# Value product with the probabilities stationary, division by the softmax sum after it

## The diff under test

The value product took the values as the stationary operand (32 columns) and moved the transposed probabilities; now each 112x112 block of the transposed probabilities, high and low, is stationary and the 32 value columns move. Its result has the queries on partitions, so `acc` does too, and the transposes and the copy behind the stage are gone. The probabilities are no longer multiplied by the reciprocal of their sum; the accumulating step multiplies by it, once for each of the unit's two blocks of queries.

```diff
@@ -701,11 +701,10 @@
         prob = sb("prob2", [TS, UNITS, 3 * TS])
         keys_of = lambda qt: slice(qt * TS, (2 * qt + 1) * TS)
         probT = sb("probT", [TS, 2, 2, 3, TS], F32R)
-        acc = sb("acc", [2 * R, T])
+        acc = sb("acc", [TS, NT, 2 * R])
         low = sb("low2", [TS, UNITS, 2])
         total = sb("total2", [TS, UNITS, 2])
         rinv = sb("rinv2", [TS, UNITS, 2])
-        sums = prob[:].rearrange("p u k -> p (u k)")[:, 0:NT * 2 * R].rearrange("p (t n) -> p t n", n=2 * R)
         ps_p = [pb("ps_k", [P, 512]), pb("ps_q", [P, 512])]
         ps_s = [pb("ps_s0", [P, 512]), pb("ps_s1", [P, 512])]
         ps_t = [pb("ps_pt0", [P, 512]), pb("ps_pt1", [P, 512])]
@@ -713,10 +712,10 @@
         zz_in = keep["zz_in"]
         vb_in = [sem("vb_in0"), sem("vb_in1")]
         proj_done, qk_hi, qk_lo = (sem(n) for n in ("proj_done", "qk_hi", "qk_lo"))
-        s_done, low_ready, exp_done, rinv_ready, prob_ready = (sem(n) for n in ("s_done", "low_ready2", "exp_done2", "rinv_ready2", "prob_ready"))
+        s_done, low_ready, exp_done, rinv_ready = (sem(n) for n in ("s_done", "low_ready2", "exp_done2", "rinv_ready2"))
         pt_done, pt_hi, pt_lo, pv_done, o_added, acc_zero = (sem(n) for n in ("pt_done", "pt_hi", "pt_lo", "pv_done", "o_added", "acc_zero"))
         k_zero = sem("k_zero")
-        sums_done, sums_ready, attn_ready = sem("sums_done"), sem("sums_ready"), sem("attn_ready")
+        attn_ready = sem("attn_ready")
         nc.clear_and_free_semaphores(keep["spent"])
         passed = keep["passed"]
         block = ctx.enter_context(nc.Block())
@@ -829,7 +828,7 @@
                     last.then_inc(s_done, 1)
                 t, _ = at(PT)
                 if t is not None:
-                    wait(pe, prob_ready, t.count * 2)
+                    wait(pe, exp_done, t.count * 2)
                     wait(pe, pt_lo, t.count - 2)
                     for n, (qt, kt) in enumerate(((0, 0), (1, 0), (1, 1))):
                         last = nc.tensor.transpose(ps_t[t.u % 2][0:TS, n * TS:(n + 1) * TS],
@@ -840,21 +839,15 @@
                     wait(pe, pt_lo, v.count)
                     if v.x == 0:
                         wait(pe, vb_in[vpar], (v.pair - vpar) * 8 + 16)
-                    if v.head == 0:
-                        wait(pe, o_added, v.pair * 8 + (v.x // 2 - 1))
-                    for n, (kt, b) in enumerate(((0, 0), (1, 0), (1, 1), (0, 1))):
-                        last = nc.tensor.matmul(ps_o[v.bi][0:2 * R, kt * TS:S],
-                                                vb[:, vpar, v.blk * BT + v.bi * 2 + kt, v.head, :],
-                                                probT[:, v.u % 2, b, 2 * kt:kt + 2, :],
-                                                start=(v.head == 0 and n == 0), stop=(v.head == 1 and n == 3))
+                    wait(pe, o_added, (v.count - 2) * 2)
+                    for qt, blocks in enumerate((((0, 0),), ((1, 0), (2, 1)))):
+                        for block_of, kt in blocks:
+                            for b in range(2):
+                                last = nc.tensor.matmul(ps_o[v.u % 2][0:TS, qt * 2 * R:(qt + 1) * 2 * R], probT[:, v.u % 2, b, block_of, :],
+                                                        vb[:, vpar, v.blk * BT + v.bi * 2 + kt, v.head, :],
+                                                        start=(kt == 0 and b == 0), stop=(kt == qt and b == 1))
                     last.then_inc(pv_done, 1)
             schedule(pe, quarter)
-
-            pe.wait_ge(o_added, 8 * HP)
-            for t in range(NT):
-                last = nc.tensor.transpose(ps_s[0][0:TS, t * 2 * R:(t + 1) * 2 * R], acc[:, t * TS:(t + 1) * TS],
-                                           keep["ident"][0:2 * R, 0:2 * R])
-            last.then_inc(sums_done, 1)
 
         @block.scalar
         def _(act):
@@ -935,18 +928,18 @@
                                             probT[:, t.u % 2, 0].rearrange("p b t -> p (b t)").bitcast(F32),
                                             ALU.subtract).then_inc(pt_lo, 1)
                 v, _ = at(PV)
-                if v is not None and v.head == 1:
+                if v is not None:
                     wait(dve, pv_done, v.count)
                     wait(dve, acc_zero, 1)
-                    cols = slice((v.blk * BT + v.bi * 2) * TS, (v.blk * BT + v.bi * 2 + 2) * TS)
-                    nc.vector.tensor_tensor(acc[:, cols], ps_o[v.bi][0:2 * R, 0:S], acc[:, cols], ALU.add).then_inc(o_added, 1)
+                    wait(dve, rinv_ready, v.count)
+                    wait(dve, o_added, (v.count - 1) * 2)
+                    for qt in range(2):
+                        to = acc[:, v.blk * BT + v.bi * 2 + qt, :]
+                        nc.vector.scalar_tensor_tensor(out=to, in0=ps_o[v.u % 2][0:TS, qt * 2 * R:(qt + 1) * 2 * R],
+                                                       scalar=rinv[:, v.u, qt:qt + 1], in1=to, op0=ALU.mult, op1=ALU.add).then_inc(o_added, 1)
                 if s is not None:
                     wait(dve, exp_done, s.count * 2)
                     nc.vector.reciprocal(rinv[:, s.u], total[:, s.u]).then_inc(rinv_ready, 1)
-                    wait(dve, rinv_ready, s.count)
-                    for qt in range(2):
-                        nc.vector.tensor_scalar(prob[:, s.u, keys_of(qt)], prob[:, s.u, keys_of(qt)], rinv[:, s.u, qt:qt + 1],
-                                                None, ALU.mult).then_inc(prob_ready, 1)
                 if pair is not None and x in (4, 6):
                     split_low(pair + 1, 1 - ppar, (x - 4) // 2)
 
@@ -955,10 +948,8 @@
             nc.vector.memset(acc[:], 0.0).then_inc(acc_zero, 1)
             schedule(dve, quarter)
 
-            dve.wait_ge(sums_done, 1)
-            nc.vector.tensor_copy(sums, ps_s[0][0:TS, :].rearrange("p (t n) -> p t n", n=2 * R)).then_inc(sums_ready, 1)
-            dve.wait_ge(sums_ready, 1)
-            nc.vector.tensor_tensor(keep["attn_a"], sums[:, :, 0:R], sums[:, :, R:2 * R], ALU.add).then_inc(attn_ready, 1)
+            dve.wait_ge(o_added, 2 * 16 * HP)
+            nc.vector.tensor_tensor(keep["attn_a"], acc[:, :, 0:R], acc[:, :, R:2 * R], ALU.add).then_inc(attn_ready, 1)
 
 
 def ffn(nc, dram, keep, weights, zh):
```

## What the kernel has to compute

```python
x = x + cross(layernorm(x), ctx, mask)
z = layernorm(x)
q, k, v = heads(rmsnorm(z, ln1_w) @ Wq.T), heads(... @ Wk.T), heads(... @ Wv.T)
scores = where(causal, einsum('bqhd,bkhd->bhqk', q, k) / 8, min)
attn = einsum('bhqk,bkhd->bqhd', softmax(scores), v).reshape(b, s, d) @ Wo.T
mod = 0.1 * tanh(attn @ A)                  # A: 1024 x 16
h = rmsnorm(z, ln2_w)
x = x + z + (silu(h @ W_in.T + mod * (h @ A) @ B) * (h @ W_up.T)) @ W_down.T
```

## Baseline

| what | value |
|---|---|
| time, median of 3 runs | 2751.94 us (2747.82 to 2753.39) |
| the profiled execution's own time | 2750.37 us |
| its span | 2748.4 us |
| TensorE matmul busy (PE) | 2608.9 us, 95% |
| TensorE weight load busy (PEld) | 2307.2 us, 84% |
| VectorE busy (DVE) | 1846.3 us, 67% |
| ScalarE busy (ACT) | 1050.9 us, 38% |
| value product, first to last start | 470.7 to 918.1 us |

### Its profile

How to read it: one execution, slowest core, us unless ns; L and a number is a source line. 1 busy time by engine, 2 the same in 40 slices (tenths; PEclk the granted TensorE clock), 3 DMA queues, 4 the chain that set the end, 5 groups by cost and what they waited for, 6 DMA issues and landing times.

```text
span 2748.4 us, 41623 instructions
## 1 busy us (share of the span) xinstructions
PE 2608.9 (95%) x13344; PEld 2307.2 (84%) x13344; DVE 1846.3 (67%) x3480; ACT 1050.9 (38%) x2036; POOL 713.0 (26%) x511
## 2 busy tenths in 40 slices
PE   6999997999999589999999999988999999999998
PEld 3888887998989478888888888867888888888887
DVE  4877764777767866666665666577666666666656
ACT  3655553665656332322232223323232323222321
POOL 0011012000000533232323242334332333333231
PEclk8999998999999799999999999999999999999999
DMA  7877779000010021121112111134111111111122
GB/s 247 252 241 244 237 220 298 23 24 24 24 45 2 20 109 63 55 69 47 64 52 69 59 58 53 64 134 178 63 55 67 50 62 54 69 47 62 54 69 77
DMA packets 90796, 254.49 MB, mean 93 GB/s; under 512 B 9334, under 2 KB 33878, under 8 KB 90686
## 3 DMA queue, kind: packets, MB, share of 16 engines
q1 hardware_dynamic: 85054, 227.44, 25.0%
q0 software_dynamic: 5632, 25.69, 2.7%
HBM read 218.98 MB, written 34.12 MB: 92 GB/s over the span
## 4 chain that ended last, share of the span: by engine, by line
PE 60%; DVE 3%; DMA 1%; POOL 1%; issue 1%; ACT 0%; SPq 0%; POOLq 0%; DVEq 0%
PE ps_d L1228 22%; PE ps_w L1209 10%; PE ps_z L1209 10%; PE ps_x L1209 9%; PE ps_y L1209 9%; DVE tz L1453 1%; DMA w_raw<-in_w_up 1%; DVE w L1359 0%; DMA z_first<-zT_dram 0%; PE ps_y L1217 0%; PE ps_w L1217 0%; POOL gate L1167 0%; DMA w_raw<-in_w_in 0%; DVE z_first L1453 0%; DVE out_acc L1400 0%
## 5 line engine op out<-in xcount | busy, mean ns | idle before, releaser
L1228 PE MATMUL ps_d<-wd,hid 128*128 128x512 f32 x2688 | 623.4, 393 | 16.8 <-DVE out_acc L1400 9.2
L1228 PEld LDWEIGHTS ps_d<-wd,hid 128*128 128x128 f32 x2688 | 509.2, 190 | 124.7 <-DVE out_acc L1400 10.1
L1143 POOL TENSOR_TENSOR w_raw<-w_raw,ln 128x1024 f32<-128x1024 f32 x128 | 241.1, 1904 | 827.9 <-DMA w_raw<-in_w_up 489.3
L1400 DVE TENSOR_TENSOR out_acc<-ps_d,out_acc 128x512 f32<-128x512 f32 x448 | 307.8, 688 | 167.4 <-PE ps_d L1228 163.5
L1271 ACT ACTIVATE wd<-wd_raw 128x1024 fp32r<-128x1024 f32 x64 | 67.9, 1062 | 565.4 <-PE ps_d L1228 467.7
L1359 DVE TENSOR_TENSOR w<-w_raw,w 128x512 fp32r<-128x512 f32 x257 | 203.8, 794 | 19.9 <-ACT w L1266 19.7
L1266 ACT ACTIVATE w<-w_raw 128x512 fp32r<-128x512 f32 x257 | 157.0, 623 | 128.8 <-POOL w_raw L1143 102.2
L1286 ACT ACTIVATE gate<-gate 128x448 f32<-128x448 f32 x128 | 73.9, 577 | 265.5 <-DVE gate L1371 265.5
L1153 POOL TENSOR_TENSOR w_raw<-w_raw,s_tmp 128x512 f32<-128x512 f32 x65 | 86.2, 1327 | 285.6 <-DVE w L1359 284.8
L431 PE MATMUL ps_s<-z_first 128*112 128x376 f32 x768 | 141.7, 341 | 5.4 <-DVE low L589 3.1
L461 PE MATMUL ps_r<-z_last,pT 128*112 128x512 f32 (+1 forms) x576 | 142.1, 406 | 1.8 <-DVE pT L575 1.8
(11 more groups left out here) (209 smaller groups left out, 5112.6 us busy)
## 6 DMA issues: line engine op xcount, KB each, us to landing
w_raw<-in_w_in SPq DMA_DIRECT2D x66, 512.0 KB, 4.2
w_raw<-in_w_up SPq DMA_DIRECT2D x64, 512.0 KB, 4.4
wd_raw<-in_w_down SPq DMA_DIRECT2D x64, 512.0 KB, 5.2
ctT_raw<-in_ctxT SPq DMA_DIRECT2D x64, 375.0 KB, 7.0
ctx_raw<-in_ctx SPq DMA_DIRECT2D x40, 512.0 KB, 7.6
zT_dram<-z_last POOLq DMA_DIRECT2D x16, 896.0 KB, 5.4
z_first<-zT_dram SPq DMA_DIRECT2D x16, 896.0 KB, 11.4
xa<-in_x SPq DMA_DIRECT2D x16, 448.0 KB, 8.1
```

Of the source, the lines that this page charges most:

```text
L1143: nc.gpsimd.tensor_tensor(raw[:, i], raw[:, i], keep["ln2"][:].unsqueeze(2).to_broadcast([P, DC, P]), ALU.mult).then_inc(weights.scaled, 1)
L1228: last = nc.tensor.matmul(ps_d[(2 * k + at) % 4][:], hid[:, g, u, j * P:(j + 1) * P], wd[:, g, v, h * 512:(h + 1) * 512], start=(g == 0 an ...
L1400: nc.vector.tensor_tensor(part, ps_d[(2 * k + at) % 4][:], part, ALU.add).then_inc(added, 1)
```

## Measured

Run time went up by 0.66%.

The changed kernel takes 2770.09 us, median of 5 runs (2766.68 to 2774.1); the kernel before, run beside it, 2753.39 us (2747.82 to 2755.59). The ratio is 1.0066, 95% interval 1.0052 to 1.008: slower by 0.7%, some 17 us. The profiled execution has a span of 2769.6 us for 2748.4 before.

A forecast was written before the change was run, and what follows sets the result against it. TensorE was taken to bound the self-attention stage, so its part of a quarter and the waits at the stage's end count. The terms +7 -3 -2 -2.4 us sum to about nothing: 2750 us, range 2738 to 2770.

The forecast's parts named there:

- the three ways: Whole kernel's time: faster by over 0.2% at 0.35, within 0.2% at 0.33, slower at 0.32.
- the pace of weight loads on TensorE: Self-attention value product: loads set its time, 0.06 us apiece, six 0.36 us; with the projection's load, about +7 us.
- From below: Bound on load pace from 16 transposes at the stage's end: 0.106 us apiece at half clock, 0.05 at full.
- from above: Bound on load pace from six transposes with 128-column loads and 112 moved columns: 0.085 us apiece.
- The next projection's first load: Behind the value product: no longer hidden by a long matmul, some 0.03 us more a quarter.
- The waits for VectorE: Steady part of self-attention, where the value product starts just behind VectorE: estimated 3 us back.
- The stage's end: Self-attention's end: drain wait goes, 2 us; 16 transposes and the copy out of PSUM go, 2.4 us.
- the strongest way to the other side: Value product: load and short matmul cost 0.085 us or more a pair; 128 quarters lose +27 us, about 2771 us.

## Afterwards

### Why the prediction was wrong

The forecast was 2750 us, 2738 to 2770, with about equal chances for the three ways. The kernel takes 2770.09 us and is slower by 0.7%.

The main cause is the pace of weight loads on TensorE, and that is the step that failed. The prediction had the right mechanism (six short matmuls go at the pace of their 112-column loads, not of their 32 columns) and the wrong size: 0.06 us a pair of load and matmul, 0.36 us for six. A pair takes 0.098 us, six take 0.59 us, where the four long matmuls before held TensorE for 0.376 us in the median. That the loads set it is shown by two runs of the changed kernel: with 64 moved columns instead of 32 six pairs still took 0.59 us and the kernel 2770.06 us; with 56 loaded columns instead of 112 (which leaves out half of the attention sums) five of the six pairs came every 0.052 us, and the kernel took 2740.1 us, 0.9976 of the kernel before instead of 1.0066. Loaded columns are also the rows of the result, and the two were not told apart.

The size was read from the wrong neighbours, and by the length of their stretches. From below the prediction took 16 transposes at the stage's end, 112 loaded and 32 moved columns, 1.70 us at half clock, 0.106 us apiece, and halved that for full clock; from above six transposes of the cross-attention, 0.51 us, 0.085 us apiece. By their starts the 16 are 0.093 us apart (the 1.70 us hold the whole length of the last one, 0.276 us). The six are 0.095 to 0.099 us apart, and only the step to the matmul behind them is short, 0.028 us; so 0.085 us was no bound from above. Nor is theirs the pace of a load: they load 128 columns, the transposes of the self-attention 112, both move 112, and both start 0.095 us or a little more apart.

That a pair goes with the clock is right: the changed kernel's own value product takes 0.098 us a pair at full clock and, in the drain behind the last projection, 0.187 us at half clock. TensorE's timeline there, and the stretch around it with its granted clock in the last column but two:

```profile
937.16 1.28 PE L846 MATMUL ps_o<-vb,probT 112*112 112x32 f32 x6
938.29 0.81 PE L834 MATMUL ps_pt<-ident,prob 112*112 112x112 f32 x3
```

```profile
935.00:938.00 3.00, 3.00 (x19) 3.00 (x18) 1.88 (x10) 1.85 (x8) 0.00 (x0) 0.50 0.00 0
```

From 937.16 to 938.29 it is 1.13 us for six, at granted clock 0.50. But a pair in a transpose does not have the pace of a pair in a product. With the last eight of the 16 transposes turned into plain fp32r matmuls of the same shape, at the same clock, the fp32 transposes came every 0.093 us and the matmuls every 0.187 us; turned into fp32r transposes they came every 0.113 us. So it is the mode more than the number type; a product on fp32 operands was not run. The number of rows is not the reason: with 32 rows instead of 112 in the value product, the pairs between the first and the last still came every 0.098 us.

The Trainium skill, "TensorE: Matmul & The Clock Gate", section "LDWEIGHTS (loading the stationary operand)", has a load take its columns divided by 1.2, in ns, whatever the rows: by estimate 93 ns for 112 columns and 47 ns for 56. The measured 0.098 and 0.052 us at full clock are near that, and the run with 32 rows agrees. At half clock the product's 0.187 us is twice that figure and the fp32 transposes' 0.093 us equals it, so there the measurement decides: a product's pace follows the clock.

The kernel before held a nearer neighbour, its scores: four fp32r matmuls with 112-column loads. By their starts they take 0.05, 0.10, 0.15 and 0.10 us, 0.406 us a quarter in the median or 0.10 us each on average. The second moves 112 columns and takes 0.10 us; in the old value product, with 32-column loads, matmuls of 112 columns took 0.05 us. That this is the pace of the loads fits, but no run changed the scores.

The next projection's first load, no longer hidden, was put at 0.03 us. The projection takes 0.07 us more, 2.526 us in the median for 2.454: by single starts its second matmul began 0.288 us after its first, where it had been 0.215 us. The two together were put at 0.06 us a quarter, +7 us over 128 quarters (7.7 by that product); they make 0.283 us a quarter, +34 us over the 120 quarters that have a projection.

The waits for VectorE were put at 3 us back, and more came. What the 120 quarters took beyond their median fell by 11.2 us, from 18.0 to 6.8 us. Of that 5.0 us came in ordinary quarters (4.6 us before, nothing after). The other 6.2 us came at the two turns of the loop over pairs of heads, which the prediction did not have: 13.47 us before, 7.23 us after. TensorE and the granted clock (last column but two) at the first turn before the change:

```profile
669.43 1.30 PE L811 MATMUL ps_k<-z_first,w 128*128 128x448 f32 x4 [1.84 <-DVE q_stack L917]
672.36 3.35 PE L811 MATMUL ps_k<-z_first,w 128*128 128x448 f32 x8 [1.63 <-issue]
```

```profile
670.10:676.90 6.80, 5.17 (x18) 4.18 (x18) 0.57 (x3) 0.00 (x0) 0.00 (x0) 0.50 0.03 7
```

and after it:

```profile
683.63 4.14 PE L810 MATMUL ps_k<-z_first,w 128*128 128x448 f32 x12 [1.92 <-issue]
```

```profile
684.50:687.90 3.40, 3.40 (x12) 2.97 (x11) 0.00 (x0) 0.00 (x0) 0.00 (x0) 0.50 0.02 7
```

Before the change TensorE stands idle twice at a turn and then has half clock (1.2 GHz) for 6.8 us; after it, once and for 3.4 us. The second turn shows the same. The profile shows nothing that TensorE waits for in the second of the two gaps, so why it went is open.

Moving the division was not needed for either return: with the division back in its old place, VectorE busy 74.78 us in 100 instead of 60.89, it was 5.2 us at the turns and 1.0 us in the other quarters, and the kernel took 2768.92 us, 1.0079 of the kernel before, an interval that overlaps with the change's. In the run with 56 loaded columns, whose quarter is nearly as short as before (3.504 us for 3.458) and whose division is moved, it was 5.6 and 1.8 us; in both runs the clock fell at one of the two turns only. So in ordinary quarters either takes most of the wait, a longer quarter of TensorE or less work for VectorE; in the changed kernel both are there, and the second buys nothing more that the time shows. Each of these figures is from one profile. That the longer quarter simply gives VectorE the time it lacked fits these runs and was only argued.

The stage's end was put at 4.4 us back, drain and the transposes with their copy; 2.8 us came, from 17.69 to 14.89 us. How much comes depends on when the granted clock falls. The stretch at half clock at the stage's end before the change:

```profile
915.90:921.40 5.50, 3.73 (x27) 2.95 (x27) 2.15 (x6) 0.45 (x1) 0.00 (x0) 0.50 0.00 0
```

and after it:

```profile
933.60:942.00 8.40, 7.76 (x43) 7.54 (x42) 5.47 (x27) 3.47 (x13) 0.00 (x0) 0.50 0.00 0
```

It grew from 5.5 to 8.4 us. In the run with 64 moved columns, whose work there is the same but for these columns, it was 3.3 us, and the stage's end took 13.4 us, 4.3 us less than before the change.

The time of the strongest way to the other side, 0.085 us or more a pair and 2771 us, is within 1 us of what was measured. It came out so by luck, by errors that cancel: at 0.098 us a pair the loss was larger, 34 us, and the return, 14 us, was larger too.

### What to carry to other kernels

In this kernel a matmul of 448 columns hid the next load (the projection's matmuls, with 128 loaded columns each, start 0.204 us apart, about four times the 0.05 us that 112 columns took behind 32-column loads), and one of 32 or 64 columns did not (0.098 us a pair with 112 loaded columns, either way). So a change that makes the wide operand stationary and moves a narrow one has to be counted in loaded columns: loads times columns before and after, here 4 x 32 and 6 x 112 a quarter. Take the price of a load from a row with the same kind of matmul (type and mode, product or transpose), not only the same shape, and read it from the distances between starts, not from a stretch divided by its count: 0.106 and 0.085 us apiece were 0.093 and 0.095 us by starts. Time taken off an engine that is not the bound is worth what the bound waited for it, and part of that can go away by itself when the bound becomes slower: here 4.6 us, of which 1.0 us was left when the division was put back.

### What the runs showed of the hardware that was not expected

At half clock, loads of 32x112 with 32 moved columns came every 0.093 us as fp32 transposes, every 0.113 us as fp32r transposes and every 0.187 us as fp32r matmuls.

Going over between matmuls of 112 or 128 rows and matmuls of 32 rows cost 0.29 us a quarter: the run with 32 rows in the value product, which does less work, took 2800.08 us, 1.02 of the kernel before (1.0182 to 1.0218). The extra time stands at the passages, 0.16 us in front of the value product, 0.10 us from its first start to the projection's first and 0.03 us in the projection, and hardly between the six.

With 56 loaded columns the first of the six pairs kept 0.095 us right behind the transposes, and took 0.067 to 0.073 us where it started 0.18 us or more after the last transpose's start, while the other five took 0.052 us.
